# Indirect transfers that wait for the plan's exponentials and gelus, in a two-layer attention and mixture-of-experts kernel

### Which function is being tuned?

```python
x = _layernorm(x + _L0_attn_ref(x, w_qkv, w_out))          # causal
x = _layernorm(x + _L0_ffn_ref(x, ...))                    # 8 experts, top 2, relu, hidden 256
x = _layernorm(x + _L1_attn_ref(x, ...))                   # not causal, with biases
x = _layernorm(x + _L1_ffn_ref(x, ...))                    # 15 experts, top 3, gelu * linear, plus a shared expert
```

### Which lines change?

`paces()` walks through the plan once and notes, for every scatter and gather, how many exponentials (ScalarE's attention softmax) and how many gelus (ScalarE, experts of layer 1) the plan has ahead of it. Before issuing the transfer GpSimd waits until that many have finished. The constants that feed the plan are also new, so that the order on all engines is another. The work itself, its tiles and buffers stay.

```diff
+def paces():
+    done = {"exp": 0, "gelu": 0}
+    at = {}
+    for name, x in PLAN:
+        if name in done:
+            done[name] += 1
+        elif name in ("scatter", "gather"):
+            at[(name,) + x] = done["exp"], done["gelu"]
+    return at
+
+
+PACE = paces()
...
+            def keep_pace(*step):
+                exps, gelus = PACE[step]
+                if exps:
+                    pool.wait_ge(exped.sem, exps)
+                if gelus:
+                    pool.wait_ge(gelued.sem, gelus)
+
             def scatter(a, blk, k):
...
+                keep_pace("scatter", a, blk, k)
                 pool.indirect_dma_start(xs[g % 2], bass.IndirectOffsetOnAxis(ypos[L][:, 2 * b + blk, k:k + 1], 0),
                                         X[:, 2 * b + blk, :], None).then_inc(scattered[g].sem, DMA)
...
+                keep_pace("gather", q, blk, k)
                 pool.indirect_dma_start(G[i][:, blk, k, :], None, yd[g],
```

In `PRM` nearly every constant changes. The last line, which dates the table copies (`ld`) and the clearing of the pages (`clear`), and the start of the layer 1 experts (`f1`) read:

```diff
-       "f1": 275.43, "f1_step": (16.34, 88.88),
...
-       "ld": (139.44, 66.35, 233.96, 0.0, 261.09), "clear": (326.65, 165.06), "comb": 397.38}
...
+       "f1": 359.24, "f1_step": (17.17, 65.3), "f1_g": (187.68, 283.59), "f1_gap": (24.31, 179.15),
...
+       "ld": (400.0, 9.54, 30.23, 87.22, 251.8), "clear": (354.9, 83.81), "comb": 400.0}
```

More of the change, by code:

```diff
@@ L150, in shared_y_bank @@
     return ("N", "T1")[b % 2]
[L153 to L157, removed]
[8 rows of a table removed]
-       "shift": (-44.77, -60.0, -24.47, 46.07, 45.16, 17.24, -14.25, -28.88, -39.89, 39.67, -60.0, -55.45, 33.41, 13.03, -59.66, 51.1, 3.17, -33.13, 13.79, 4.61, -8.21, -8.96, 11.15, 60.0, 3.86, -0.46, -45.17, 49.41, -37.27, -60.0, -34.76, -42.98),
-       "ld": (139.44, 66.35, 233.96, 0.0, 261.09), "clear": (326.65, 165.06), "comb": 397.38}
+PRM = {"l_stack": 6.92, "l_max": (6.83, 7.63), "l_x": (3.3, 8.11), "l_w": (7.62, 6.44), "l_y": (4.26, 4.94),
+       "period": (49.71, 32.3, 155.95), "first": (27.24, 19.91, 11.96, 164.58), "lag_s": (7.83, 16.81, 64.44, 8.7),
+       "step_s": (3.81, 3.57, 0.21, 0.3), "lag_t": (22.35, 21.05, 35.4, 41.23), "step_t": (2.54, 1.74, 2.98, 7.64),
+       "lag_o": (0.47, 4.44, 11.97, 6.58), "v": (373.0, 327.53, 118.88, 64.89),
+       "lag_r": (25.36, 53.94, 34.77, 15.18), "pre": (400.0, 134.38), "pre_w": (56.61, 113.06), "gap": 35.96,
[8 rows of a table added]
+       "shift": (-36.8, -13.7, -42.32, 19.38, 23.24, 46.32, -6.65, -45.76, -27.79, 60.0, -21.69, -17.66, 44.02, 58.73, -31.35, 58.73, -4.68, -25.89, 13.29, 3.29, -8.58, -3.47, 8.44, 60.0, 6.49, -0.25, -44.72, 60.0, -29.33, -56.47, -45.45, -59.74),
+       "ld": (400.0, 9.54, 30.23, 87.22, 251.8), "clear": (354.9, 83.81), "comb": 400.0}
 def plan():
```

### What does the profiler show before the change?

How to read it: one execution, slowest core, us unless ns; L and a number is a source line. 1 busy time by engine, 2 the same in 40 slices (tenths; PEclk the granted TensorE clock), 3 DMA queues, 4 the chain that set the end, 5 groups by cost and what they waited for, 6 DMA issues and landing times.

```text
span 1066.4 us, 23185 instructions
## 1 busy us (share of the span) xinstructions
PE 907.6 (85%) x7486; PEld 760.3 (71%) x7486; DVE 678.8 (64%) x2209; ACT 547.3 (51%) x1320; POOL 442.9 (42%) x688
## 2 busy tenths in 40 slices
PE   5797999488999988989999987889989999989810
PEld 4686888476999967757788865666667788878710
DVE  3565776355654447869753685888776465478853
ACT  1353666244555554655766665567656654434300
POOL 7000100007600056447600186324777157377774
PEclk9898999789999999889999997999998999989965
DMA  4565566837477544344576434332444799887321
GB/s 80 101 114 134 124 128 128 170 68 172 90 179 181 153 73 68 44 102 84 113 207 175 100 65 66 47 41 44 89 91 122 218 266 338 281 283 227 114 61 55
DMA packets 111512, 138.49 MB, mean 130 GB/s; under 512 B 12036, under 2 KB 85794, under 8 KB 111394
## 3 DMA queue, kind: packets, MB, share of 16 engines
q1 hardware_dynamic: 100002, 114.97, 46.7%
q0 software_dynamic: 10240, 20.99, 7.4%
q10 hardware_dynamic: 1152, 1.05, 0.5%
HBM read 70.25 MB, written 42.48 MB: 106 GB/s over the span
## 4 chain that ended last, share of the span: by engine, by line
PE 50%; DMA 17%; POOL 10%; issue 9%; SPq 6%; DVE 5%; ACT 2%; POOLq 0%; DVEq 0%; ACTq 0%
DMA QK<-parts 9%; PE bank_O L1126 6%; PE bank_N L1218 5%; PE bank_FH L1206 5%; POOL xs L871 5%; PE bank_S L1081 4%; DMA G<-yd,ypos 4%; PE bank_S L1079 3%; PE bank_T L1108 3%; POOL G L885 3%; PE bank_T L1104 3%; PE bank_T L1106 3%; SPq L730 3%; PE bank_S L1077 2%; PE bank_M L1050 2%
## 5 line engine op out<-in xcount | busy, mean ns | idle before, releaser
L1292 DVE TENSOR_REDUCE mp<-bank_S 128x3 f32<-128x384 f32 (+1 forms) x512 | 303.8, 619 | 154.1 <-PE bank_S L1081 112.7
L942 ACT ACTIVATE P<-bank_T 128x384 f32<-128x384 f32 (+1 forms) x512 | 259.4, 543 | 89.1 <-PE bank_T L1108 61.0
L885 POOL DMA_INDIRECT G<-yd,ypos x160 | 154.7, 967 | 87.6 <-issue 52.1
L871 POOL DMA_INDIRECT xs<-X,ypos x160 | 155.8, 974 | 48.6 <-issue 44.8
L1126 PE MATMUL bank_O<-P,V 128*32 128x256 f32 (+1 forms) x2048 | 128.3, 369 | 0.5 <-ACT OT L949 0.4
L1077 PE MATMUL bank_S<-QK 96*128 96x256 f32 x512 | 112.5, 323 | 13.3 <-DMA QK<-parts 6.6
L1104 PE MATMUL bank_T<-QK 128*128 128x256 f32 x512 | 110.8, 319 | 5.9 <-ACT P L942 5.0
L1079 PE MATMUL bank_S<-rmat 128*128 128x256 f32 x256 | 92.3, 360 | 26.5 <-DMA QK<-parts 25.1
L822 POOL TENSOR_TENSOR rstd<-mv,half 128x2 f32<-128x2 f32 x48 | 9.5, 198 | 227.5 <-DVE mv L1345 227.2
L1081 PE MATMUL bank_S<-QK 96*128 96x128 f32 (+1 forms) x512 | 103.5, 290 | 0.0
L1077 PEld LDWEIGHTS bank_S<-QK 96*128 96x128 f32 x512 | 80.4, 203 | 31.6 <-DVE mp L1292 20.0
(11 more groups left out here) (171 smaller groups left out, 1705.6 us busy)
## 6 DMA issues: line engine op xcount, KB each, us to landing
QK<-parts SPq DMA_DIRECT2D x192, 128.0 KB
QK<-wtab SPq DMA_DIRECT2D x76, 257.0 KB, 3.9
W<-w_in SPq DMA_DIRECT2D x46, 321.0 KB, 4.5
QK<-xs SPq DMA_DIRECT2D x38, 256.0 KB, 4.7
yd<-P SPq DMA_DIRECT2D x38, 256.0 KB, 4.0
xs<-zeros SPq DMA_DIRECT2D x17, 512.0 KB, 7.9
xp<-xs SPq DMA_DIRECT2D x22, 256.0 KB, 3.7
yd<-yb SPq DMA_DIRECT2D x22, 256.0 KB, 3.9
```

The lines of the kernel that those rows point to most:

```text
L871: pool.indirect_dma_start(xs[g % 2], bass.IndirectOffsetOnAxis(ypos[L][:, 2 * b + blk, k:k + 1], 0), X[:, 2 * b + blk, :], None).then_inc( ...
L885: pool.indirect_dma_start(G[i][:, blk, k, :], None, yd[g], bass.IndirectOffsetOnAxis(ypos[L][:, 2 * b + blk, k:k + 1], 0))\
L942: act.activation(P[:, (h // 4) % 2, h % 4, 0:n], bank[("T0", "T1")[h % 2]][:, 0:n], ACT.Exp, scale=SCALE)\
L1292: dve.tensor_reduce(mp[:, a % 2, 0:n, h], bank[("S0", "S1")[h % 2]][:, 0:n * w] .rearrange("p (a c) -> p a c", a=n), AX.X, ALU.max).then_i ...
```

### How fast was the old version?

| | before |
|---|---|
| median of three runs | 1068.75 us |
| the profiled execution | 1068.17 us, span 1066.4 us |
| TensorE (PE) busy | 907.6 us, 85% of the span |
| VectorE (DVE) busy | 678.8 us, 64% |
| ScalarE (ACT) busy | 547.3 us, 51% |
| GpSimd (POOL) busy | 442.9 us, 42% |
| granted TensorE clock, mean | 0.929 of full speed |
| scatters (L871) | 160, mean 974 ns |
| gathers (L885) | 160, mean 967 ns |

### What was predicted before the run?

TensorE was taken to bound the kernel until about 926 us, then GpSimd's 96 serial gathers, with no gain there. Gains of 9, about 4 and some 4 us took 1068.75 less 17 to about 1052 us, range 1025 to 1079.

### What happened to the run time?

The kernel now needs 2.1% more time.

The changed kernel took 1091.94 us (median of ten runs, 1086.68 to 1095.44), the kernel before 1069.49 us beside it. The ratio is 1.0209, with a 95% interval from 1.0182 to 1.0237: slower by about 22 us.

A forecast was written before the change was run, and what follows sets the result against it.

The forecast's parts named there:

- The waits' own cost is hidden before 926 us, because GpSimd idles more than half of the span: Before the tail, on GpSimd: at most 640 added semaphore waits, counted as costing nothing while TensorE carries the chain.
- The new order recovers half of TensorE's 18.4 us stall for the stacked queries and keys, and 8 us of other waits: On TensorE: 9 us from the stacked QK copy stall, about 4 us idle time in 400 to 800 us, some 4 elsewhere.
- the 17 us: Whole kernel: the total gain forecast, taken off 1068.75 us to give about 1052 us.
- A burst that is spread no longer meets the stacks of the attention: Scatters or gathers, one each 1.26 us, held to the exponentials planned ahead, so they no longer meet attention's stacks early.
- The strongest way to the other side: Tail gathers wait for late gelus, held GpSimd delays norms' powers: 15 us lost, nothing won, 1084 us; slower by over 1%: 0.21.

### Why was the prediction wrong?

**The main cause.** The waits made the kernel slower, not the new order. With the new order and no wait the kernel took 1070.95 us, against 1069.9 for the kernel before; with the old order and the waits 1091.15 us, against 1091.94 for the whole change. GpSimd serves the other engines in its own program order, and it was made to wait for ScalarE, which in turn depends on work that stands behind GpSimd. Any lag in ScalarE thus becomes a lag of GpSimd, and part of it comes back to ScalarE later. That the waits cause the loss is shown by these runs; how they do it, in the next two paragraphs, is read from single traces.

**How a lag comes back, at the gathers.** The trace of the changed kernel shows one turn of this loop after the first gathers of the tail, the 96 gathers with which GpSimd ends the kernel. VectorE, in its own order, stands 7.08 us for gathered rows (G) before it can get to the next activations (hT); its timeline (start, duration, idle time before it):

```profile
950.19 1.13 DVE L1536 SCALAR_TENSOR_TENSOR X<-G,wk,X 128x128 f32<-128x128 f32 x3 [7.08 <-DMA G<-yd,ypos]
951.23 0.42 DVE L1518 TENSOR_TENSOR P<-bank_N,QK 128x256 f32<-128x256 f32 x1
951.57 0.47 DVE L1505 SCALAR_TENSOR_TENSOR hT<-bank_S,QK,gl 128x256 f32<-128x256 f32 x1
```

TensorE, in the same kernel, stands 6.93 us for that hT, and the product that the next gelu needs (bank_O) is behind it:

```profile
952.19 1.19 PE L1243 MATMUL bank_T<-QK,hT 128*128 128x128 f32 x4 [6.93 <-DVE hT L1505]
953.17 1.06 PE L1231 MATMUL bank_O<-xpT,QK 128*128 128x256 f32 x2
```

ScalarE's timeline there: the gelu stands 9.24 us for TensorE.

```profile
955.12 0.47 ACT L1028 ACTIVATE gl<-bank_O,QK 128x256 f32<-128x256 f32 x1 [9.24 <-PE bank_O L1231]
```

Then GpSimd, which had its data and nothing else to do, stands 3.76 us until 956.37 for this very gelu. Without the waits VectorE and TensorE stop at the same place for nearly as long (6.16 and 6.01 us), but GpSimd gathers on, one every 1.25 us. Since the tail is a chain of 96 gathers in series on GpSimd, what it loses there is lost for good: the train took 133 us instead of 125. Of these 8 us, 4.4 stand in three pauses put down to gelus (3.76, 0.78 and 0.80 us, less the usual 0.30 each), and most of the rest in pauses put down to VectorE's combine, which frees the gathers' buffers (the longest 1.88 us). What comes back is seen in VectorE's waits for gathered rows over the whole execution, first without the waits, then in the changed kernel (us in total, times, longest):

```profile
DVE X L1534 <- DMA G<-yd,ypos: 37.8, 16, 6.2
DVE X L1536 <- DMA G<-yd,ypos: 47.9, 19, 7.1
```

ScalarE's waits ahead of its gelus rose with them, from 69.3 to 75.5 us in all. With the waits on gelus alone the kernel took 1078.6 us, 8 us above the new order without waits.

**How a lag comes back, at the scatters.** With the waits ahead of the scatters alone the kernel took 1080.02 us. GpSimd's small operations stand behind the held scatters in its program. In that run VectorE has the variance of one norm ready at 754.07 us, and its power on GpSimd (the norm's inverse square root, rstd) starts only behind the scatters, at 761.09 (a row of VectorE's timeline, then GpSimd's):

```profile
753.77 0.30 DVE L1369 BATCH_NORM_AGGREGATE mv<-st 128x2 f32<-128x6 f32 x2
...
760.07 0.99 POOL L895 DMA_INDIRECT xs<-X,ypos  x1 [0.17 <-issue]
761.09 0.20 POOL L838 TENSOR_TENSOR rstd<-mv,half 128x2 f32<-128x2 f32 x1
...
762.27 0.20 POOL L843 TENSOR_TENSOR rstd<-rstd 128x2 f32<-128x2 f32 x1
763.00 1.08 POOL L895 DMA_INDIRECT xs<-X,ypos  x1 [0.53 <-ACT X L1001]
```

and ScalarE, whose timeline in the same run follows, stands for it, with the next exponentials further behind in its program:

```profile
762.50 0.88 ACT L1001 ACTIVATE X<-X,rstd 128x128 f32<-128x128 f32 x2 [3.47 <-POOL rstd L843]
```

At the same place without waits the power stood behind scatters too, and ScalarE stood 2.56 us, so here the held scatters added 0.9 us. Over the whole execution ScalarE's waits for GpSimd's powers and routing rose from 13.8 and 14.8 us to 22.7 and 21.2 us. The scatters themselves come late as well: the 60 of the third group (the first of layer 1), back to back on GpSimd, took 92.5 us from first to last instead of 86.6 without waits, and the first page load of layer 1, which waits for the last of them, moved from 826.20 us to 837.71. TensorE hardly stood for these pages, though (0.2 us over the whole execution, 1.2 us without waits), while the last product of the attention ahead of them started 11 us later too (846.73 against 835.75). So here the lag is in the attention itself and not in a wait for pages. No run parts the late small operations from the late scatters.

The Trainium skill, page "PSUM — Partial Sum Buffer", section "Engine vs sequencer instructions", says that the queues of ScalarE, VectorE and GpSimd are strictly first in, first out. The trace above agrees: the power, ready at 754.07 us, did not pass the scatters ahead of it and started at 761.09.

**"The waits' own cost is hidden before 926 us, because GpSimd idles more than half of the span": wrong, and the step that failed.** The prediction let TensorE carry the chain until the tail begins at 926 us and so priced the waits ahead of it at nothing. But GpSimd is on that chain already in the kernel before: between 737 and 824 us the chain of work that ended last spends 43.6% of its time in the scatters of the third group (32.4% with the new order and no wait). A piece of it in the kernel before (start, us, what) goes from scatters over a routing difference and an exponential to TensorE:

```profile
810.17 0.96 POOL xs L871
811.13 0.30 issue
811.44 0.96 POOL xs L871
...
822.02 0.25 POOL dm L836
822.60 0.59 ACT P L942
823.23 0.99 PE bank_T L1104 x4
```

The loss had two parts. The tail's first gather began at 941.5 us instead of 928.9 without waits, 13 us of lag from the stage that was to hide them (its last attention product started at 848.44 us instead of 835.75), and the train of the tail's gathers was stretched by a further 8 us. The idle share is a mean over stages: within a burst GpSimd issues back to back, and other engines wait for what stands behind the burst. A wait that finds its count reached does cost nothing that shows: gathers still follow each other with 0.30 us between them.

**"The new order recovers half of TensorE's 18.4 us stall for the stacked queries and keys, and 8 us of other waits": wrong.** The stall of TensorE for the stacked copy was 18.5 us after the change and 18.3 us in the new order without waits. The new order by itself gave a ratio of 1.0015 (0.9985 to 1.0046), so none of the 17 us came. New dates for the table copies were taken for a gain without a row that showed the stall shrink.

**"A burst that is spread no longer meets the stacks of the attention": hardly seen, and no gain.** TensorE's waits for the stacked copies fell from 31.7 to 29.0 us in all. Its busy share stayed at 85.84 and 88.54 of 100 us in the two stretches with indirect transfers (600 to 800 us; 86.57 and 87.66 before).

**The strongest way to the other side (gathers held by late gelus, powers of the norms late behind a held GpSimd, 1084 us): the right mechanism, given too little weight and too small a size.** With the waits on gelus alone, its first half, the kernel took 1078.6 us. With both waits at the gathers alone it took 1084.25 us and at the scatters alone 1080.02 us, so each place cost about 9 to 13 us, and together they come to about the 21 us between no wait and both. That the norms' powers are what is late at the scatters was not run by itself. The rival put 15 us on it all and 0.21 on a slower kernel; the loss was 22 us.

### What carries over to other kernels?

Before adding a wait that holds an engine to a plan, follow what else that engine issues in order behind it, and whether the awaited engine needs any of that: if so, the wait closes a loop in which a lag can come back. Here GpSimd running ahead of the plan was slack for the others; take it away only where a row shows the collision that it causes. When a change comes with a new order, run the order and the mechanism apart first: two runs settled here which of them carried the loss (1070.95 us with the new order alone, 1091.15 us with the waits alone).

### What did the runs show beyond that?

Executions of one program differ by several microseconds on the same chip (1066.56 to 1077.4 us in ten runs of the new order without waits). Up to the first page of layer 1 the kernel with gelu waits alone has no wait that the one without has not; yet its profiled execution began that page load 4.7 us later (830.92 against 826.20 us). A difference of that size between two single traces is thus no evidence, which is why the share of single groups of gathers stays open here.
